# An explicit order for the last phases of a pipelined recurrence, and the last transpose on TensorE

## The edit

The shared loop now ends after phase 29. From phase 30 on, each engine has a written list of calls. In it ScalarE takes the two silu halves of tile 31 ahead of rounding tile 30, VectorE takes three `up_quarter` calls of tile 30 between `norm_mean(31, 2)` and `normed(31)`, and TensorE takes `out_product(31)` one up product after the last step. For tile 31 alone the bf16 copy and the DMA transpose are replaced: ScalarE and VectorE round one half each, TensorE turns each half in four 128x128 transposes into an up bank, and ScalarE and VectorE move one half each to `hq_t`. The other tiles keep the DMA.

```diff
-FIRST_PHASE, END_PHASE = -3, TILES + 5
+FIRST_PHASE, LAST_PHASES = -3, 30
+END_TILE = TILES - 1
...
+        h_t = [b[:, :].bitcast(F16)[:, 0:HALF].rearrange("p (j n) -> p j n", j=JB // 2) for b in u_bank]
...
             def turn_h(tile):                                  # sync engine
-                if not active(tile):
+                if not active(tile) or tile == END_TILE:
                     return
...
             # ScalarE
+            def round_first_half(tile):
+
+                after(act, h_scale_done, tile)
+                after(act, hq_done, tile - 1)
+                nc.scalar.activation(h_round[:, 0:HALF], h[:, 0:HALF], ACT.Copy, bias=MAGIC_16,
+                                     scale=h_scale[:, 0:1]).then_inc(h_half_round[0], 1)
+
+            def turned_first_half(tile):
+                act.wait_ge(h_half_turned[0], JB // 2)
+                after(act, down_done, tile - 2)
+                nc.scalar.activation(hq_t[tile % 2][:, 0:JB // 2, :], h_t[0], ACT.Copy,
+                                     bias=-F16_MAGIC).then_inc(hq_half_done[0], 1)
...
+            new_state(31, 6)
+            silu_half(30, 1)
+            new_state(31, 7)
+            silu_half(30, 0)
+            h_rounded(29)
+            h_integers(29)
+            y_integers(31)
+            silu_half(31, 1)
+            silu_half(31, 0)
+            h_rounded(30)
+            h_integers(30)
+            round_first_half(31)
+            turned_first_half(31)
...
             # VectorE
+            def round_second_half(tile):
+                after(dve, h_scale_done, tile)
+                after(dve, hq_done, tile - 1)
+                nc.vector.tensor_scalar(h_round[:, HALF:INNER], h[:, HALF:INNER], h_scale[:, :], MAGIC_16, ALU.mult,
+                                        ALU.add).then_inc(h_half_round[1], 1)
+
+            def turned_second_half(tile):
+                dve.wait_ge(h_half_turned[1], JB // 2)
+                after(dve, down_done, tile - 2)
+                nc.vector.tensor_scalar(hq_t[tile % 2][:, JB // 2:JB, :], h_t[1], -F16_MAGIC, None,
+                                        ALU.add).then_inc(hq_half_done[1], 1)
...
+            kept_high(31, 7)
+            max_quarter(29, 2)
+            max_quarter(29, 1)
+            output(27)
+            h_largest(29)
+            h_clipped(29)
+            h_inverse(29)
+            h_scaling(29)
+            residual(31)
+            norm_stats(31, 2)
+            norm_mean(31, 2)
+            up_quarter(30, 2)
+            up_quarter(30, 0)
+            up_quarter(30, 3)
+            normed(31)
+            y_largest(31)
+            y_stepsize(31)
+            y_scaling(31)
+            y_rounded(dve, 31)
+            max_quarter(30, 0)
+            up_quarter(30, 1)
+            gate_up_step(31)
+            max_quarter(30, 1)
+            max_quarter(30, 3)
+            max_quarter(30, 2)
+            down_step(29)
+            h_largest(30)
+            h_clipped(30)
+            h_inverse(30)
+            h_scaling(30)
+            output(28)
+            down_step(30)
+            up_quarter(31, 0)
...
+            output(29)
+            h_largest(31)
+            h_clipped(31)
+            h_inverse(31)
+            down_step(31)
+            h_scaling(31)
+            round_second_half(31)
+            turned_second_half(31)
+            output(30)
+            output(31)
...
             # TensorE
+            def turn_h(tile, j):
+                n = j // (JB // 2)
+                if j % (JB // 2) == 0:
+                    pe.wait_ge(h_half_round[n], 1)
+                    after(pe, up_done[2 * n + 1], tile)
+                nc.tensor.transpose(h_t[n][:, j % (JB // 2), :], low_half(h_round)[:, j * P:(j + 1) * P],
+                                    ident_f16[:, :]).then_inc(h_half_turned[n], 1)
+
             def down_block(tile, j):
...
                 if j == 0:
...
-                    after(pe, hq_t_done, tile, 16)
+                    if tile != END_TILE:
+                        after(pe, hq_t_done, tile, 16)
                     after(pe, out_done, tile - 1)
+                if tile == END_TILE and j % (JB // 2) == 0:
+                    pe.wait_ge(hq_half_done[j // (JB // 2)], 1)
...
+            hi_products(31, 7)
+            lo_products(31, 7)
+            inner_product(30, wup_q, u_bank, u_done, 1, 0)
+            for n in range(0, 2):
+                out_product(31, n)
+            inner_product(30, wup_q, u_bank, u_done, 1, 1)
+            down_block(28, 0)
+            for n in range(0, 2):
+                turn_y(31, n)
...
+            for n in range(2, 8):
+                down_block(29, n)
+            for n in range(0, 2):
+                down_block(30, n)
+            for n in range(0, 4):
+                turn_h(31, n)
+            for n in range(2, 8):
+                down_block(30, n)
+            for n in range(4, 8):
+                turn_h(31, n)
+            for n in range(0, 8):
+                down_block(31, n)
```

More of the change, by code:

```diff
@@ L190, in gated_recurrence_ffn @@
         hq_done = sem("hq_done")
+        h_half_round, h_half_turned, hq_half_done = (sems(n, 2) for n in ("h_half_round", "h_half_turned", "hq_half_done"))
         def active(tile):
@@ L342, in _ @@
             pool.wait_ge(pool_const, 1)
-            for p in range(FIRST_PHASE, END_PHASE):
+            for p in range(FIRST_PHASE, LAST_PHASES):
                 kept_full(pool, nc.gpsimd, p - 1, 6)
@@ L364, in _ @@
                 kept_low(pool, nc.gpsimd, p, 5)
+            kept_full(pool, nc.gpsimd, 29, 6)
+            kept_low(pool, nc.gpsimd, 29, 6)
+            kept_full(pool, nc.gpsimd, 29, 7)
+            kept_low(pool, nc.gpsimd, 29, 7)
+            kept_full(pool, nc.gpsimd, 30, 0)
+            kept_low(pool, nc.gpsimd, 30, 0)
+            kept_full(pool, nc.gpsimd, 30, 1)
+            kept_low(pool, nc.gpsimd, 30, 1)
+            kept_full(pool, nc.gpsimd, 30, 2)
+            kept_low(pool, nc.gpsimd, 30, 2)
+            variance(29, 2)
+            reciprocal_root(29, 2)
+            kept_full(pool, nc.gpsimd, 30, 4)
+            kept_low(pool, nc.gpsimd, 30, 4)
+            kept_full(pool, nc.gpsimd, 30, 5)
+            kept_low(pool, nc.gpsimd, 30, 5)
+            kept_full(pool, nc.gpsimd, 30, 6)
+            kept_low(pool, nc.gpsimd, 30, 6)
+            kept_full(pool, nc.gpsimd, 30, 7)
+            kept_low(pool, nc.gpsimd, 30, 7)
+            kept_full(pool, nc.gpsimd, 31, 0)
+            kept_low(pool, nc.gpsimd, 31, 0)
+            kept_full(pool, nc.gpsimd, 31, 1)
+            kept_low(pool, nc.gpsimd, 31, 1)
+            kept_full(pool, nc.gpsimd, 31, 2)
+            kept_low(pool, nc.gpsimd, 31, 2)
+            variance(30, 2)
+            reciprocal_root(30, 2)
+            kept_full(pool, nc.gpsimd, 31, 4)
+            kept_low(pool, nc.gpsimd, 31, 4)
+            kept_full(pool, nc.gpsimd, 31, 5)
+            kept_low(pool, nc.gpsimd, 31, 5)
+            kept_full(pool, nc.gpsimd, 31, 6)
+            kept_low(pool, nc.gpsimd, 31, 6)
+            kept_full(pool, nc.gpsimd, 31, 7)
+            kept_low(pool, nc.gpsimd, 31, 7)
+            add_bias(31)
+            variance(31, 2)
+            reciprocal_root(31, 2)
         @block.scalar
@@ L526, in _ @@
                 prepare(p, 1)
+            h_rounded(26)
+            new_state(29, 2)
+            gate_tanh(30)
+            new_state(29, 3)
+            gate_in_units(30)
+            fresh_share(30)
+            new_state(29, 4)
+            h_integers(26)
+            new_state(29, 5)
+            silu_half(27, 1)
+            new_state(29, 6)
+            y_integers(28)
+            new_state(29, 7)
+            seed(30)
+            new_state(30, 0)
+            input(31)
+            new_state(30, 1)
+            new_state(30, 2)
+            silu_half(28, 0)
+            new_state(30, 3)
+            h_rounded(27)
+            new_state(30, 4)
+            gate_tanh(31)
+            fresh_share(31)
+            new_state(30, 5)
+            gate_in_units(31)
+            silu_half(28, 1)
+            new_state(30, 6)
+            h_integers(27)
+            new_state(30, 7)
+            seed(31)
+            new_state(31, 0)
+            y_integers(29)
+            new_state(31, 1)
+            new_state(31, 2)
+            silu_half(29, 0)
+            new_state(31, 3)
+            h_rounded(28)
+            new_state(31, 4)
+            silu_half(29, 1)
+            y_integers(30)
+            new_state(31, 5)
+            h_integers(28)
+            new_state(31, 6)
[11 more added lines that the diff above has]
+            turned_first_half(31)
         @block.vector
@@ L861, in _ @@
                 normed(p - 1)
+            kept_high(29, 4)
+            y_largest(28)
+            y_stepsize(28)
+            y_scaling(28)
+            kept_high(29, 5)
+            y_rounded(dve, 28)
+            candidate(30)
+            kept_high(29, 6)
+            retained(31)
```

(202 more changed lines are left out.)

2 lines of the change are left out of this document (added).

## The program it belongs to

```python
x = x + _L0_xattn_ref(_layernorm(x), ctx, ctx, Wi, bi, Wg, bg, A, Bm, Wo, bo, decay)
x = x + _L0_ffn_ref(_layernorm(x), w_gate, w_up, w_down)      # x: 16 x 256 x 256

def step(carry, xs):                      # 256 steps, one after the other
    r, state = carry
    r = decay * r + kt * vt
    inp = (qt * r).reshape(B, D) @ Wi.T + bi
    gate = sigmoid(inp @ Wg.T + bg)
    blended = gate * state + (1.0 - gate) * inp
    state = tanh(blended @ A.T + inp @ Bm.T)
    out = state @ Wo.T + bo

def _act_quant(x):
    scale = 127.0 / clip(max(abs(x), axis=-1), 1e-05)
    return clip(round(x * scale), -128.0, 127.0) / scale

gate = silu(_bitlinear(x, w_gate))        # 256 -> 1024, ternary weights
up = _bitlinear(x, w_up)
return _bitlinear(gate * up, w_down)      # 1024 -> 256, activations quantized again
```

## Where the time went without the edit

| | |
|---|---|
| Measured time, median of 3 | 410.33 us (409.65 to 411.07) |
| Profiled execution's own time | 409.97 us, span 408.0 us |
| Busy: PE, DVE, ACT, POOL | 367.5, 342.9, 260.5, 208.6 us |
| PE busy, last five of 40 slices, tenths | 9, 8, 8, 3, 3 |
| DVE busy, last five slices, tenths | 8, 8, 6, 8, 1 |
| PE clock granted, last five slices, tenths | 9, 9, 6, 9, 5 |
| `h`, one quarter (128x256), x128 | 416 ns each |
| `h_max`, one quarter, x128 | 411 ns each |
| `silu`, one half (128x512), x64 | 688 ns each |
| `h_round` (128x1024), x32 | 1140 ns each |

### Profiler output for the unedited kernel

One profiled execution on the slowest core, in us unless ns is written; L12 is line 12 of the kernel. 1 busy time (PEld: TensorE's weight loads), 2 busy tenths in 40 slices (PEclk: granted clock), 3 DMA queues, 4 the chain that ended last, 5 costly groups with the idle time before them and its releaser, 6 DMA issues.

```text
span 408.0 us, 16498 instructions
## 1 busy us (share of the span) xinstructions
PE 367.5 (90%) x5790; PEld 331.4 (81%) x5880; DVE 342.9 (84%) x1316; ACT 260.5 (64%) x694; POOL 208.6 (51%) x681
## 2 busy tenths in 40 slices
PE   1488999999999999999999999999999999998833
PEld 1477888889899999999898999999999998986412
DVE  4256779899999999999999999999999999988681
ACT  2436557676666776677767766667666776665532
POOL 2135566555555655555565655556555555644200
PEclk9957699999999999999999999999999999999695
DMA  8900112224242334343323232234333422103222
GB/s 261 369 27 2 40 42 63 59 64 74 52 74 72 81 80 80 81 80 79 81 58 82 57 86 59 67 75 81 80 80 81 80 55 50 39 26 37 54 52 64
DMA packets 54035, 30.83 MB, mean 76 GB/s; under 512 B 36417, under 2 KB 52929, under 8 KB 53569
## 3 DMA queue, kind: packets, MB, share of 16 engines
q1 hardware_dynamic: 53376, 28.72, 29.6%
q10 hardware_dynamic: 576, 1.05, 0.8%
HBM read 17.17 MB, written 4.19 MB: 52 GB/s over the span
## 4 chain that ended last, share of the span: by engine, by line
PE 78%; issue 7%; DVE 5%; ACT 3%; POOL 3%; DMA 2%; SPq 1%; another core or an unknown queue 0%; POOLq 0%; DVEq 0%; ACTq 0%
PE z_bank L869 26%; PE z_bank L919 15%; PE front L899 7%; PE down_bank L1003 7%; PE front L912 6%; PE z_bank L953 6%; PE u_bank L989 5%; PE g_bank L989 3%; PE front L964 2%; DMA bo_sb<-bo 1%; POOL kept_lo L232 1%; ACT state L377 1%; PE g_bank L974 1%; ACT silu L452 1%; DMA hq_t<-hq 1%
## 5 line engine op out<-in xcount | busy, mean ns | idle before, releaser
L224 POOL TENSOR_TENSOR kept<-state,scaled_gate 128x32 f32<-128x32 f32 x223 | 58.2, 261 | 124.0 <-ACT state L377 122.9
L377 ACT ACTIVATE state<-z_bank 128x32 f32<-128x32 f32 x256 | 50.6, 198 | 99.1 <-PE z_bank L869 94.8
L869 PEld LDWEIGHTS z_bank<-kept_hi,a_part 128*128 128x128 f16 x2040 | 84.3, 97 | 23.7 <-DVE kept_hi L620 8.8
L869 PE MATMUL z_bank<-kept_hi,a_part 128*128 128x16 f16 x2040 | 89.8, 170 | 5.3 <-DVE kept_hi L620 2.9
L869 PE MATMUL z_bank<-kept_lo,a_part 128*128 128x16 f16 x2040 | 90.8, 171 | 2.6 <-DVE kept_lo L232 1.0
L869 PEld LDWEIGHTS z_bank<-kept_lo,a_part 128*128 128x128 f16 x2040 | 69.0, 96 | 9.2 <-POOL kept_lo L232 1.9
L232 POOL TENSOR_TENSOR kept_lo<-kept,kept_hi 128x32 f16<-128x32 f32 x223 | 57.8, 259 | 26.9 <-DVE kept_hi L620 13.5
L620 DVE TENSOR_TENSOR kept_hi<-state,scaled_gate 128x32 f16<-128x32 f32 x255 | 49.2, 193 | 21.4 <-ACT state L377 18.3
L1003 PE MATMUL down_bank<-w_q,hq_t 128*128 128x256 bf16 x256 | 58.4, 282 | 8.4 <-DVE x_out L810 5.4
L452 ACT ACTIVATE silu<-g_bank,gu_step 128x512 f32<-128x512 f32 x64 | 44.0, 688 | 16.7 <-remote 12.8
L753 DVE TENSOR_TENSOR h<-silu,u_bank 128x256 f32<-128x256 f32 x128 | 53.0, 416 | 0.8 <-ACT h_round L460 0.6
(11 more groups left out here) (90 smaller groups left out, 693.1 us busy)
## 6 DMA issues: line engine op xcount, KB each, us to landing
x_in<-x SPq DMA_DIRECT2D x32, 128.0 KB, 2.3
ctx_in<-ctx_t SPq DMA_DIRECT2D x32, 128.0 KB, 2.5
x_res<-x SPq DMA_DIRECT2D x32, 128.0 KB, 2.3
out<-x_out SPq DMA_DIRECT2D x32, 128.0 KB, 1.7
w_f<-w_gate SPq DMA_DIRECT2D x1, 1024.0 KB, 7.0
w_f<-w_up SPq DMA_DIRECT2D x1, 1024.0 KB, 9.0
w_f<-w_down SPq DMA_DIRECT2D x1, 1024.0 KB, 11.1
hq_t<-hq SPq DMA_TRANSPOSE x32, 3.3
```

Source lines behind the costliest of these rows:

```text
L224: ops.tensor_tensor(kept[:, :, :], state_before(eng, tile, s), scaled_gate[tile % 2][:, :, s, :], ALU.mult).then_inc(kept_done[s], 1)
L377: nc.scalar.activation(state[tile % 2][:, :, s, :], z[tile % 2][:, :, s, :], ACT.Tanh, scale=z_scale).then_inc(state_done[s], 1)
L869: last = nc.tensor.matmul(z[tile % 2][:, n, s, :], a_part[part][:, k, n * P:(n + 1) * P], kept_part[:, k, :], start=False, stop=True, skip ...
```

## Expected

The recurrence bounds the kernel until the last state, then one latency chain, sharing its stretch with DVE work on tiles 30 and 31. Order 0.9 us plus transpose 1.3 us make 2.2 us: 408.1 us, range 406.0 to 409.7.

## Timing with the edit

New time over old: 0.9954, so close to no change.

The changed kernel takes 408.06 us (median of 7 runs, 407.12 to 409.11) against 410.11 us for the kernel before (median of 7 runs beside it). The ratio is 0.9954, with a 95% interval of 0.9934 to 0.9974: about 2 us faster. The profiled execution took 408.03 us, its span 405.8 us instead of 408.0.

A forecast was written before the change was run, and what follows sets the result against it.

The forecast's parts named there:

- the stretch from rounding to down product: Tile 31's rounding to its down product: 3.9 to 4.1 us instead of 5.38, so about 1.3 us come back.
- the shared down bank: Before tile 31's down product: the one bank waits for `output(30)`, 0.5 us, so only 1.3 of 4.1 us come back.
- The order: Written lists after the last state: tile 31's rounding comes about 0.9 us earlier, with nothing gained in the recurrence.
- three quarters of `h`: At the rounding of tile 31: taken to be already done by then, with no time of its own given.
- The earlier and faster output product: Last output product, 1.46 us before: earlier start and denser TensorE give 0.6 us, the leading down blocks gone 0.3 more.
- Three `up_quarter` calls ahead of `normed(31)`: VectorE, in the gap before `normed(31)`: three calls are about 0.4 us too much for it.
- The silu halves of tile 31, put ahead of tile 30's rounding: ScalarE: the halves no longer wait behind tile 30's rounding, closing two short gaps of about 0.4 us in all.
- an output moved forward: Ahead of the last maximum: an output operation of 0.5 us moves in.
- The other side: Phases 30 and 31: denser lists delay kept shares, 16 steps lose 0.2 us each, 3.2 in all; 411.4 us, chance 0.07.

## Afterwards

### Why the prediction was right

**The main cause is the end of the chain.** The forecast was that rounding tile 31 in halves and turning it on TensorE makes the stretch from rounding to down product 3.9 to 4.1 us instead of 5.38, worth 1.3 us. The trace has 4.00 us, 1.38 us less, and the terms came out as forecast: with their gaps 0.77 us for the half rounding (forecast 0.6), 0.61 and 0.44 for the transposes (0.5 each), 1.28 for six down blocks of tile 30 (1.4), 0.37 for the copy (0.4), 0.53 for the output of tile 30 (0.5). With only the cast and the DMA put back the stretch was 5.41 us and the kernel took 409.17 us against 410.20 for the kernel before; with only the transposes in the old order it was 4.13 us and the kernel took 408.54 us. The 1.38 us are two thirds of the 2.05 us by which the changed kernel is faster.

**Why not the 4.1 us of cast and DMA.** The forecast said that the shared down bank keeps part of them: the down product of tile 31 must wait for the output of tile 30. That holds. With a bank of its own for it the wait of 0.90 us between the last transpose and the down product was gone, and the kernel took 406.25 us against 410.27, though a later fall of the clock helped it too. The other part is real work: a half rounding, eight transposes, and six down blocks of tile 30 between them.

**The order came out in its sum by luck.** The forecast gave the lists of calls 0.9 us up to the rounding of tile 31. Its own terms do not add up to that: 0.6 + 0.3 - 0.4 + 0.4 - 0.5 = 0.4 us. For the other half microsecond it has no term, only the remark that three quarters of `h` would be done already. The three quarters taken early saved nothing: from the rounding of `y` to the rounding of tile 30 it was 3.87 us before and 4.01 after. The trace has 0.85 us, but 0.17 us of it were there before phase 30 began, 0.30 us came from the recurrence, for which the forecast had nothing, and 0.38 us from the chain behind the last state. So it is chance that the whole came out at the forecast 408.1 us, and that the chain's 0.38 us are near the 0.4 of the terms, for each of them was off:

- The earlier and faster output product was priced at 0.6 + 0.3 us. The residual came 1.42 us after the last state instead of 2.95, so 1.53 us. Here the mechanism was right and the size wrong: the product itself is only 0.31 us faster (1.15 us instead of 1.46), but it starts 1.22 us sooner, since a gate product and an up product (0.44 and 0.43 us) stood ahead of it as well as the three down blocks (0.64 us). Fillers (matmuls whose results nothing reads) that kept the clock up in the kernel before gave 0.86 us with the order unchanged, so the granted clock, which before had fallen to 0.50 at 378 us, can account for over half.
- Three `up_quarter` calls ahead of `normed(31)` were to cost 0.4 us. They cost nothing: residual to rounding of `y` is 3.58 us in both traces. VectorE had 0.48 us idle there in the kernel before, waiting for GpSimd's root, and in the one after the three quarters (1.08 us from 384.09) end just when the root does.
- The silu halves of tile 31, put ahead of tile 30's rounding, were to give 0.4 us, less 0.5 for an output moved forward. Instead 1.15 us were given back. That is the step that failed: it looked at the wait that would go (silu behind the rounding) and not at those that would take its place, both made long by the half clock, since the idle stretch of TensorE had moved. The rounding of tile 30 now stood 0.83 us behind its scale, waiting for the silu halves and their gate products. Then TensorE stood 0.67 us for the output of tile 28 with an up product of tile 31 behind it. With 14 filler matmuls that held the clock at 1.00 in the same order the rounding followed its scale by 0.04 us, the first quarter of `h` of tile 31 came 1.66 us sooner and the kernel took 406.51 us: the half clock is shown to be a cause of both delays. With the up products ahead of that down block the quarter came 0.89 us sooner and the kernel took 406.50 us; as the clock returned earlier in that trace too, the order's own share is not shown, and 0.9 us at the later clock is an estimate.

**The other side did not come.** The forecast's way to a slower kernel was 0.2 us more for each of the 16 steps of tiles 30 and 31. (Added to 408.1 us that is 411.3, not 411.4.) The stretch from 301 us to the last state was 80.94 us before and 80.64 after. Four more kernels with the lists had 80.52 to 80.63 us there; with the old loop it was 80.69 us with the transposes alone and 80.85 with the fillers. As the kernel with the transposes alone has the same instructions there as the kernel before, the same code differs by 0.25 us between two traces. So the lists cost the recurrence nothing, and that they shorten it is not shown.

**What stays open.** The lists alone gained 0.9 us and the transposes alone 1.7 to 1.9, together more than the 1.9 to 2.05 of both; the intervals are about 0.6 to 0.8 us wide to each side, so this is no contradiction. The traces give a reason for part of it: the same lists gave the rounding of tile 31 at 14.87 us after the last state in two kernels (the lists alone, and the one with the extra bank) and at 15.55 in the changed one, by when the clock returned. What sets that moment was not found.

### What to carry to other kernels

In a draining pipeline, price each stretch at the clock that TensorE will have there: moving work forward also moves the idle stretch, and the half clock behind it, onto other products. When one wait is removed from a chain, look in each engine's new order for an operation that waits and stands ahead of one on the chain; here a down block of tile 29 ahead of the up products of tile 31, and silu halves ahead of a rounding that was ready, gave back more than the 0.4 us that the silu order was to bring. A latency of a few microseconds at the very end (cast, DMA transpose) is worth replacing by short work on idle engines, and a spare PSUM bank for the last tile is then the next thing to look at.

### What the runs showed of the hardware

- Idle TensorE time could be filled at a profit: 14 matmuls of 128x512 whose results nothing reads made the changed kernel faster (ratio to the kernel before 0.9894 instead of 0.9954), and fillers in the old loop gave 0.9981.
- The moment at which the clock returns differs between kernels whose instructions are the same up to there: near 391 us with the lists and the DMA, near 393 us in the changed kernel, with the last state at 381.12 and 381.64 us. The moment at which it falls differs too: near 378 us in the kernel before and near 380 us with the transposes alone, whose instructions are the same up to there; the last output product took 1.46 us in the first and 1.72 us in the second, where the clock was at 0.50 throughout.
- The recurrent steps hardly feel the half clock. At 0.50 the last steps before took 1.33 us (380.78 to 382.11), at 1.00 after 1.32 us (380.32 to 381.64), and the last eight matmuls of a step 0.38 and 0.36 us. One step did feel it: 1.45 us in the kernel before (378.00 to 379.45), 1.31 us in the kernel with the transposes alone (377.78 to 379.09), where the clock fell later.
- Four transposes of 128x128 in 16 bits took 0.61 us with the pipeline's start and 0.44 us behind other matmuls at half clock, about 0.11 us from one to the next; a single one of the eight had a median of 314 ns. The Trainium skill, page "TensorE: Matmul & The Clock Gate", section "Part 4: PE-mode transpose", gives about 275 ns for one in one kernel's context; the traces have 289 to 314 ns at 0.50, and 219 to 314 ns with the extra bank, where the clock fell among them.
- The DMA transpose of 128x1024 took 3.06 to 3.10 us from issue to landing at the end of every kernel that kept it.
